# Second attention: diagonal blocks of a quad copied by Pool, and the keys' low parts made by Pool

## The chip, the cores and the metric

The kernel runs on one core of a Trainium2 chip. The metric is the time of one execution on the device in microseconds (us), as the median of several runs. The engines are PE (TensorE), DVE (VectorE), ACT (ScalarE), Pool (GpSimd) and SP (SyncE, which only issues DMA copies here). DMA copies can be issued by SP and by Pool.

## The reference, cut to what matters

Two transformer layers on x of shape 2 x 1024 x 128 in fp32. The second layer's attention has 16 heads of 64 and no mask:

```python
q = hidden_states @ Wq                        # (2, 1024, 1024): 16 heads of 64
k, v = jnp.split(hidden_states @ Wkv, 2, axis=-1)
scores = jnp.einsum('bid,bjd->bij', q, k) * scale
probs = jax.nn.softmax(scores, axis=2)
out = jnp.einsum('bij,bjd->bid', probs, v)    # then heads joined, @ Wo + bo
```

Before it come a causal attention and a spectral layer, after it a layer of experts; these three are not changed.

## The kernel before, in words

`full_attention` works in 16 steps, one for each pair of heads and each of the two batches. A step has 16 units: two blocks of queries (`qb`) of 512, two heads, four tiles of 128 queries. A unit is one tile of queries against all 1024 keys. The engines run through the same units, each with its own loop over `u`, and meet at semaphores:

- PE computes the scores of unit u + 2 into one of three slots (L876, L877). A product of two fp32 numbers is split into parts: keys and queries are kept as a high part and a low part (the remainder).
- DVE takes the row maximum (L950), ACT the exponential (L1049, into `probs`), and DVE transposes `probs` in blocks of 32 x 32 into `turned` (L960).
- Four units are a quad. The transposition only turns the 32 x 32 blocks in themselves. To bring each block to its place in `probsT`, a quad needs 16 moves of 32 partitions x 1024 elements, one for each pair (a, c) of a band of 32 partitions of the source and one of the destination. All are DMA copies of 128 KB: SP issues those of a = 0, 1 (`place_quad`, L829), Pool those of a = 2, 3 (`place_part_of_quad`, L1094). Where a = c, the source and the destination lie on the same 32 partitions. `turned` has two buffers and `probsT` three.
- The values product (`values`, L889) of a block of 8 units needs both of its quads landed, and starts 12 units after the block began, that is at units 12 and 4 of a step. The quads of a step are called 3, 7, 11 and 15 here, by their last unit.

Beside this runs the projection for the next step in six pieces (`PIECE_AT`: units 2, 4, 6, 11, 9, 15), through one bank of PSUM, `side`: two halves of the keys (pieces 0, 1), two of the queries (2, 3), two of the values. ACT takes the high part of a piece (L1030). The low part of the keys is made by DVE from PSUM (L969). For the queries ACT copies the bank to an SBUF tile named `copy`, of which there is one (L1035), and Pool subtracts (L1102); ACT's next copy waits until Pool has read the last one. SP then copies the keys of each half to the other 64 partitions (`copy_keys`, L820), four DMA copies. In SP's queue these stand ahead of the quads: half 0, quad 3, half 1, quad 7. In Pool's queue the order is the low parts of pieces due, then the quad.

Of the kernel before, what the change touches and what calls it, by code (L numbers as in the profile page):

```python
# [665 lines left out]
class FullPlan:  # L666
# [16 lines left out]
    VALUES_AT = [[], [], [], [], [0, 1, 2], [3, 4, 5], [6, 7], [], [], [], [], [], [0, 1, 2], [3, 4, 5], [6, 7], []]  # L683
    LOAD_AT, SPLIT_AT = 7, 8

    def unit(self, u):

        s, i = divmod(u, self.PER_STEP)
        qb, i = divmod(i, self.PER_BLOCK)
        return s, qb, i // TPB, i % TPB  # L690
# [34 lines left out]

    def low_on_pool(self, n):

        return self.KEYS <= n < self.QK

    def copies(self, s, n):  # L730

# [15 lines left out]
def full_attention(nc, T, name, bias_row, wo):  # L747
    plan = FullPlan()
# [5 lines left out]
    with ExitStack() as ctx:  # L754
# [21 lines left out]
        v_products, v_taken, keys_in = sem("v_products"), sem("v_taken"), sem("keys_in")  # L776
        scores_ready, max_ready, probs_ready = sem("scores_ready"), sem("max_ready"), sem("probs_ready")
        turned_ready, quad_in = sem("turned_ready"), [sem(f"quad_in{i}") for i in range(plan.RING)]
        quad_in_pool = [sem(f"quad_in_pool{i}") for i in range(plan.RING)]
        values_done, inv_ready, wide_ready = sem("values_done"), sem("inv_ready"), sem("wide_ready")  # L780
        spread_ready, spread_taken, attn_ready = sem("spread_ready"), sem("spread_taken"), sem("attn_ready")
# [25 lines left out]
        @block.sync  # L807
        def _(sp):
            def load_weights(g):
                if g >= 2:  # L810
                    sp.wait_ge(v_taken, (2 * (g - 2) + 2) * (plan.PIECES - plan.QK))
                    sp.wait_ge(w_lo_ready, g - 1)
                sp.dma_start(w[g % 2][:], T["l1_w"][g]).then_inc(w_in[g % 2], 16)

            def copy_keys(s, half):
                columns = slice(half * HALF, (half + 1) * HALF)
                sp.wait_ge(k_taken, plan.KEYS * s + half + 1)
                for h, rows in enumerate(HALVES):
                    for part in (k_hi, k_lo):
                        sp.dma_start(part[HALVES[1 - h], s % BATCH, h, columns].bitcast(F32),  # L820
                                     part[rows, s % BATCH, h, columns].bitcast(F32)).then_inc(keys_in, 16)

            def place_quad(m):
                sp.wait_ge(turned_ready, QUAD * (m + 1))
                if m >= plan.RING:
                    sp.wait_ge(values_done, (m - plan.RING) // L1_PER + 1)
                for a in range(2):
                    for c in range(4):
                        sp.dma_start(in_place(m, a, c), as_turned(m, a, c)).then_inc(quad_in[m % plan.RING], 16)  # L829

            for half in range(QB):
                copy_keys(0, half)
            for u in range(U):
                if (g := plan.weights_at(u, plan.LOAD_AT)) is not None:
                    load_weights(g)
                if (made := plan.piece_at(u)) is not None and made[1] < QB:
                    copy_keys(*made)
                if u % QUAD == QUAD - 1:
                    place_quad(u // QUAD)

        @block.tensor
        def _(pe):
# [37 lines left out]
            def values(n, k):  # L880
                s = n // QB
                if k == 0:
                    for m in (L1_PER * n, L1_PER * n + 1):
                        pe.wait_ge(quad_in[m % plan.RING], 128 * (m // plan.RING + 1))
                        pe.wait_ge(quad_in_pool[m % plan.RING], 128 * (m // plan.RING + 1))
                    pe.wait_ge(v_taken, (plan.PIECES - plan.QK) * (s + 1))
                    wait(pe, attn_ready, n)
                for h, rows in enumerate(HALVES):
                    last = nc.tensor.matmul(out_ps[rows, :], v[:, s % BATCH, k, rows],  # L889
                                            probsT[:, (L1_PER * n + h) % plan.RING, :, k, :], start=k == 0, stop=k == KT - 1)  # L890
                if k == KT - 1:
                    last.then_inc(values_done, 1)
# [51 lines left out]
        @block.vector  # L944
        def _(dve):
            def maximum(u):
                dve.wait_ge(scores_ready, u + 1)
                i = u % plan.PER_STEP
                wait(dve, probs_ready, u - plan.PER_STEP + 1)
                nc.vector.tensor_reduce(neg_max[:, i:i + 1], scores[:, u % plan.SLOTS, :], axis=AX.X, op=ALU.max,  # L950
                                        negate=True).then_inc(max_ready, 1)

            def turn(u):
                m, t = divmod(u, QUAD)
                dve.wait_ge(probs_ready, u + 1)
                if t == 0 and m >= plan.TURNED:
                    before = m - plan.TURNED
                    dve.wait_ge(quad_in[before % plan.RING], 128 * (before // plan.RING + 1))
                    dve.wait_ge(quad_in_pool[before % plan.RING], 128 * (before // plan.RING + 1))
                nc.vector.transpose(turned[:, m % plan.TURNED, :, :, t, :],  # L960
                                    probs[:, u % plan.PROBS, :].rearrange("p (k c i) -> p c k i", c=4, i=32)).then_inc(turned_ready, 1)

            def low(s, n, bank):
                columns, is_key = piece(n)
                b = s % BATCH
                dve.wait_ge(qk_hi, L1_PER * (plan.QK * s + n + 1))
                for h, rows in enumerate(HALVES):
                    if is_key:
                        last = nc.vector.tensor_tensor(k_lo[rows, b, h, columns], bank[rows, :],  # L969
                                                       k_hi[rows, b, h, columns].bitcast(F32), ALU.subtract)  # L970
                    else:
                        last = nc.vector.scalar_tensor_tensor(q[HALVES[1 - h], b, h, columns], bank[rows, :], L1_SCALE,
                                                              q[rows, b, h, columns].bitcast(F32), ALU.mult, ALU.subtract)
                last.then_inc(k_taken if is_key else q_taken, 1)

            def invert(n):
                dve.wait_ge(probs_ready, plan.PER_BLOCK * (n + 1))
                wait(dve, wide_ready, n)
                nc.vector.reciprocal(inv[:], sums[:, n % 2, :]).then_inc(inv_ready, 1)

            def divide(n):
                dve.wait_ge(values_done, n + 1)
                dve.wait_ge(spread_taken, n + 1)
                wait(dve, mix_ready, n)
                nc.vector.tensor_tensor(attnT[:], out_ps[:], inv_sb[:], ALU.mult).then_inc(attn_ready, 1)

            def add_mix(n):
                dve.wait_ge(mix_ready, n + 1)
                dve.wait_ge(x_biased, 1)
                s, qb = divmod(n, QB)  # L990
                first = s % BATCH * KT + qb * TPB
                tiles = slice(first, first + TPB)
                nc.vector.tensor_tensor(T["x"][:, tiles, :], T["x"][:, tiles, :], side[:].rearrange("p (t d) -> p t d", d=P),
                                        ALU.add).then_inc(mix_added, 1)

            for n in range(plan.QK):
                if not plan.low_on_pool(n):
                    low(0, n, first_bank(n))
            maximum(0)
            for u in range(plan.END):  # L1000
                n, i = divmod(u, plan.PER_BLOCK)
                if u + 1 < U:
                    maximum(u + 1)
                if u < U:
                    turn(u)
                if i == 1 and 1 <= n <= plan.BLOCKS:
                    invert(n - 1)
                if (n := plan.divide_at(u)) is not None:
                    divide(n)
                if (n := plan.add_at(u)) is not None:  # L1010
                    add_mix(n)
                if 0 < u <= U and (made := plan.piece_at(u - 1)) is not None and made[1] < plan.QK and (
                        not plan.low_on_pool(made[1])):
                    low(*made, side[:])
# [66 lines left out]
        def _(pool):  # L1081
# [6 lines left out]
            def place_part_of_quad(m):  # L1088
                pool.wait_ge(turned_ready, QUAD * (m + 1))
                if m >= plan.RING:  # L1090
                    pool.wait_ge(values_done, (m - plan.RING) // L1_PER + 1)
                for a in (2, 3):
                    for c in range(4):
                        nc.gpsimd.dma_start(in_place(m, a, c), as_turned(m, a, c)).then_inc(quad_in_pool[m % plan.RING], 16)  # L1094

            def low(s, n):
                columns, is_key = piece(n)
# [470 lines left out]
```

## Time and profile before

| | |
|---|---|
| median of 3 runs | 1509.79 us (1506.97 to 1510.02) |
| the profiled execution, its own time | 1505.26 us |
| its span, first to last instruction | 1503.5 us |
| busy, share of the span | PE 86%, DVE 83%, ACT 54%, Pool 31% |
| mean granted TensorE clock | 0.943 of full speed |

The profile is of one execution. Shares of busy time are averages over stages with different limits; the second attention is one stage of several, so it is read by itself below.

### The profile page before, as it was taken

How to read it: one execution, taken by the hardware profiler on the slowest of the kernel's cores; microseconds unless marked ns; L12 is line 12 of the kernel's file. 1: busy time of each engine (PE TensorE's matmuls, PEld its weight loads, DVE VectorE, ACT ScalarE, POOL GpSimd, SP SyncE). 2: the span in 40 equal slices, each digit the busy share in tenths (PEclk: the TensorE clock that was granted, in tenths of full speed). 3: DMA queues.
4: the chain of work that ended last, by engine and by line, in shares of the span. 5: the costliest groups of instructions: out<-in, count | busy, mean ns of one | idle time of the engine just before them, and what ended most of it. 6: DMA issues, size and time to landing. Idle time of an engine off the chain costs nothing. (4 is left out here: it accounts for less than half of the span.)

```text
span 1503.5 us, 20234 instructions
## 1 busy us (share of the span) xinstructions
PE 1296.5 (86%) x6408; PEld 783.9 (52%) x6408; DVE 1244.5 (83%) x2059; ACT 815.9 (54%) x1356; POOL 472.5 (31%) x733
## 2 busy tenths in 40 slices
PE   6999999995678888889888888989887569999998
PEld 3444444444444545445454544545453358888886
DVE  6878878825589988899888989898987469999998
ACT  2166666651556656565556646565553236566665
POOL 4312121211344434444444435543343001111110
PEclk9989999976689999999999999999999669999999
DMA  6601000000188877888888887887877139666762
GB/s 190 231 30 30 30 30 30 2 1 1 43 212 216 202 183 191 204 201 205 197 203 207 200 191 188 209 218 186 198 196 192 45 74 186 154 156 146 162 150 70
DMA packets 82090, 216.54 MB, mean 144 GB/s; under 512 B 22080, under 2 KB 31936, under 8 KB 77824
## 3 DMA queue, kind: packets, MB, share of 16 engines
q1 hardware_dynamic: 57264, 148.04, 39.7%
q0 software_dynamic: 24576, 67.14, 18.9%
q8 instruction: 52, 0.85, 0.2%
q14 instruction: 54, 0.44, 0.1%
q10 hardware_dynamic: 144, 0.07, 0.0%
HBM read 54.07 MB, written 9.96 MB: 43 GB/s over the span
## 5 line engine op out<-in xcount | busy, mean ns | idle before, releaser
L1049 ACT ACTIVATE a_probs<-a_scores,a_neg_max 128x1024 f32<-128x1024 f32 x256 | 284.7, 1113 | 189.4 <-DVE a_neg_max L950 188.6
L950 DVE TENSOR_REDUCE a_neg_max<-a_scores 128x1 f32<-128x1024 f32 x256 | 308.6, 1205 | 67.0 <-PE a_scores L877 65.9
L1094 POOL DMA_DIRECT2D a_probsT<-a_turned x512 | 248.6, 493 | 284.9 <-DVE a_turned L960 235.8
L960 DVE STREAM_TRANSPOSE a_turned<-a_probs 128x1024 f32<-128x1024 f32 x256 | 315.3, 1232 | 26.8 <-ACT a_probs L1049 13.7
L889 PE MATMUL a_out_ps<-a_probsT,a_v 128*64 128x512 f32 x1024 | 255.0, 631 | 54.9 <-DMA a_probsT<-a_turned 53.6
L876 PE MATMUL a_scores<-a_k_hi,a_q 128*128 128x512 f32 x512 | 219.8, 429 | 26.0 <-ACT a_probs L1049 22.1
L579 ACT ACTIVATE a_probsT<-a_slots 128x1024 f32<-128x1024 f32 (+1 forms) x192 | 153.4, 810 | 113.1 <-PE a_slots L401 111.7
L877 PE MATMUL a_scores<-a_k_lo,a_q 128*128 128x512 f32 x512 | 205.0, 400 | 0.0
L889 PEld LDWEIGHTS a_out_ps<-a_probsT,a_v 128*64 128x64 f32 x1024 | 73.6, 143 | 188.1 <-issue 188.1
L876 PEld LDWEIGHTS a_scores<-a_k_hi,a_q 128*128 128x128 f32 x512 | 98.6, 193 | 95.5 <-ACT a_probs L1049 41.3
L1368 ACT ACTIVATE silu<-gate 128x512 f32<-128x512 f32 x132 | 79.0, 599 | 100.1 <-PE gate L1324 100.1
L1102 POOL TENSOR_TENSOR a_q<-a_copy,a_q 64x512 fp32r<-64x512 f32 x64 | 81.5, 1273 | 151.8 <-ACT a_copy L1035 148.9
L1397 POOL TENSOR_TENSOR moe_w_lo<-moe_w,moe_w_hi 128x384 fp32r<-128x384 f32 x33 | 42.6, 1292 | 275.2 <-ACT moe_w_hi L1363 275.2
L1424 DVE TENSOR_TENSOR h_lo<-h,h_hi 128x512 fp32r<-128x512 f32 x132 | 113.7, 862 | 0.1
L877 PEld LDWEIGHTS a_scores<-a_k_lo,a_q 128*128 128x128 f32 x512 | 98.9, 193 | 16.1
L1408 DVE TENSOR_TENSOR gated<-silu,up 128x512 f32<-128x512 f32 x132 | 89.4, 678 | 8.3 <-ACT silu L1368 4.8
L513 DVE TENSOR_REDUCE a_partial<-a_slots 128x2 f32<-128x1024 f32 x64 | 77.2, 1221 | 19.2 <-PE a_slots L389 19.2
L401 PE MATMUL a_slots<-a_q,a_k 64*128 64x512 f32 (+3 forms) x384 | 86.4, 449 | 7.2 <-DVE a_wide L523 5.4
L415 PE MATMUL a_out_ps<-a_probsT,a_v 128*32 128x512 f32 (+3 forms) x768 | 88.1, 532 | 5.1 <-ACT a_out_sb L590 3.9
L638 POOL TENSOR_SCALAR_AFFINE_SELECT a_probsT<-a_probsT 128x512 f32<-128x512 f32 x64 | 40.6, 635 | 161.7 <-ACT a_probsT L579 161.7
L1419 DVE TENSOR_TENSOR h<-gated,moe_comb 128x512 f32<-128x512 f32 x128 | 87.3, 682 | 2.6 <-DMA moe_comb<-comb_dram 2.6
L1373 ACT ACTIVATE h_hi<-h 128x512 fp32r<-128x512 f32 x132 | 82.7, 626 | 6.0 <-DVE h L1419 5.8
(193 smaller groups left out, 2201.7 us busy)
## 6 DMA issues: line engine op xcount, KB each, us to landing
a_probsT<-a_turned POOLq DMA_DIRECT2D x512, 128.0 KB, 4.5
a_probsT<-a_turned SPq DMA_DIRECT2D x512, 128.0 KB, 4.3
moe_comb<-comb_dram SPq DMA_DIRECT2D x64, 512.0 KB, 6.4
a_k_hi<-a_k_hi SPq DMA_DIRECT2D x64, 128.0 KB, 2.9
a_k_lo<-a_k_lo SPq DMA_DIRECT2D x64, 128.0 KB, 3.1
moe_w<-moe_w_dram SPq DMA_DIRECT2D x33, 192.0 KB, 4.7
a_q<-stacks_dram SPq DMA_DIRECT2D x32, 128.0 KB, 2.7
a_k<-stacks_dram SPq DMA_DIRECT2D x8, 512.0 KB, 3.9
```

Of the source, the lines that this page charges most:

```text
L415: last = nc.tensor.matmul(out_ps[rows_of(h), q0:HALF], v[:, s % 2, kt, rows_of(h)], probsT[:, i % plan.RING, h, 0:HALF - q0], start=kt == ...
L579: nc.scalar.activation(probsT[:, i % plan.RING, p::2, 0:n], slots[:, slot_of[False, b], :, 0:n], ACT.Exp).then_inc(exp_taken, 1)
L876: nc.tensor.matmul(out, rows, k_hi[:, s % BATCH, h, c:c + HALF], start=True, stop=False)
L877: last = nc.tensor.matmul(out, rows, k_lo[:, s % BATCH, h, c:c + HALF], start=False, stop=True)
L889: last = nc.tensor.matmul(out_ps[rows, :], v[:, s % BATCH, k, rows], probsT[:, (L1_PER * n + h) % plan.RING, :, k, :], start=k == 0, stop= ...
L950: nc.vector.tensor_reduce(neg_max[:, i:i + 1], scores[:, u % plan.SLOTS, :], axis=AX.X, op=ALU.max, negate=True).then_inc(max_ready, 1)
L960: nc.vector.transpose(turned[:, m % plan.TURNED, :, :, t, :], probs[:, u % plan.PROBS, :].rearrange("p (k c i) -> p c k i", c=4, i=32)).th ...
L1049: nc.scalar.activation(probs[:, u % plan.PROBS, :], scores[:, u % plan.SLOTS, :], ACT.Exp, bias=neg_max[:, j:j + 1], accum_out=sums[:, n % ...
L1094: nc.gpsimd.dma_start(in_place(m, a, c), as_turned(m, a, c)).then_inc(quad_in_pool[m % plan.RING], 16)
L1408: nc.vector.tensor_tensor(gated[:, u % 2, :], silu[:, u % 2, :], up[:, u % 2, :], ALU.mult).then_inc(gated_ready, 1)
L1419: nc.vector.tensor_tensor(h[:, u % 3, :], gated[:, u % 2, :], comb[:, c % COMB, g * HALF:(g + 1) * HALF], ALU.mult).then_inc(h_ready, 1)
L1424: nc.vector.tensor_tensor(h_lo[:, u % H, :], h[:, u % 3, :], h_hi[:, u % H, :].bitcast(F32), ALU.subtract).then_inc(h_lo_ready, 1)
```

## The change

Of the 16 moves of a quad, the four with a = c become `tensor_copy` on Pool, counted by the semaphore `band_kept`. The other twelve stay DMA copies, listed in `AWAY`: the first eight are issued by SP, the last four by Pool. Pool issues its DMA copies first, then makes its four copies and waits for them. The low parts of the keys are made as those of the queries were: `low_on_pool` is now true for pieces 0 to 3, so ACT copies each piece to `copy` and Pool subtracts; DVE has no low parts any more.

```diff
+    AWAY = [(a, c) for a in range(4) for c in range(4) if a != c]
+    BY_SYNC = 8
...
     def low_on_pool(self, n):
-        return self.KEYS <= n < self.QK
+        return n < self.QK
...
+        band_kept = sem("band_kept")
...
             def place_quad(m):
...
-                for a in range(2):
-                    for c in range(4):
-                        sp.dma_start(in_place(m, a, c), as_turned(m, a, c)).then_inc(quad_in[m % plan.RING], 16)
+                for a, c in plan.AWAY[:plan.BY_SYNC]:
+                    sp.dma_start(in_place(m, a, c), as_turned(m, a, c)).then_inc(quad_in[m % plan.RING], 16)
...
             def values(n, k):
...
-                        pe.wait_ge(quad_in_pool[m % plan.RING], 128 * (m // plan.RING + 1))
+                        pe.wait_ge(quad_in_pool[m % plan.RING], 64 * (m // plan.RING + 1))
+                        pe.wait_ge(band_kept, 4 * (m + 1))
...
             def turn(u):
...
-                    dve.wait_ge(quad_in_pool[before % plan.RING], 128 * (before // plan.RING + 1))
+                    dve.wait_ge(quad_in_pool[before % plan.RING], 64 * (before // plan.RING + 1))
+                    dve.wait_ge(band_kept, 4 * (before + 1))
...
             def place_part_of_quad(m):
...
-                for a in (2, 3):
-                    for c in range(4):
-                        nc.gpsimd.dma_start(in_place(m, a, c), as_turned(m, a, c)).then_inc(quad_in_pool[m % plan.RING], 16)
+                for a, c in plan.AWAY[plan.BY_SYNC:]:
+                    nc.gpsimd.dma_start(in_place(m, a, c), as_turned(m, a, c)).then_inc(quad_in_pool[m % plan.RING], 16)
+                for a in range(4):
+                    nc.gpsimd.tensor_copy(in_place(m, a, a), as_turned(m, a, a)).then_inc(band_kept, 1)
+                pool.wait_ge(band_kept, 4 * (m + 1))
```

## Rows read from the trace of the kernel before

**Rows 1.** Windows: second attention; busy us per engine, clock, DMA share, GB/s
```profile
470.00:1130.00 660.00, 572.21 (x2587) 318.40 (x2587) 582.60 (x580) 383.93 (x669) 294.67 (x510) 0.98 0.82 200
```
**Rows 2.** Groups by line, 470 to 1130 us: busy, mean ns, idle before
```profile
L950 DVE TENSOR_REDUCE a_neg_max<-a_scores 128x1 f32<-128x1024 f32 x222 | 267.7, 1206 | 50.8 <-PE a_scores L877 49.8
...
L889 PE MATMUL a_out_ps<-a_probsT,a_v 128*64 128x512 f32 x874 | 217.9, 632 | 42.5 <-DMA a_probsT<-a_turned 41.9 <-issue 0.5
L1094 POOL DMA_DIRECT2D a_probsT<-a_turned x448 | 217.4, 493 | 236.2 <-DVE a_turned L960 187.3 <-issue 44.6 <-POOL a_q L1102 4.1
...
L1102 POOL TENSOR_TENSOR a_q<-a_copy,a_q 64x512 fp32r<-64x512 f32 x56 | 71.3, 1274 | 137.4 <-ACT a_copy L1035 134.9
...
L969 DVE TENSOR_TENSOR a_k_lo<-a_side,a_k_hi 64x512 fp32r<-64x512 f32 x52 | 35.0, 673 | 6.0 <-ACT a_k_hi L1030 5.7
...
L1035 ACT ACTIVATE a_copy<-a_side 128x512 f32<-128x512 f32 x28 | 16.7, 597 | 0.7
```
**Rows 3.** Who waited (us, times): for SP's quad copies, then for Pool's
```profile
  PE a_out_ps L889: 33.9, 19
...
  PE a_out_ps L889: 8.1, 7
```
**Rows 4.** Timeline of PE: starts of values products, each with its wait
```profile
674.05 2.80 PE L889 MATMUL a_out_ps<-a_probsT,a_v 128*64 128x512 f32 x12 [0.31 <-DMA a_probsT<-a_turned]
...
695.98 2.79 PE L889 MATMUL a_out_ps<-a_probsT,a_v 128*64 128x512 f32 x12 [1.25 <-DMA a_probsT<-a_turned]
...
722.23 2.79 PE L889 MATMUL a_out_ps<-a_probsT,a_v 128*64 128x512 f32 x12 [3.07 <-DMA a_probsT<-a_turned]
```
**Rows 5.** Timeline of the step from 684 us: start, length, engine
```profile
693.91 1.19 ACT L1030 ACTIVATE a_k_hi<-a_side 64x512 fp32r<-64x512 f32 x2
...
700.06 7.37 SPq L829 DMA_DIRECT2D a_probsT<-a_turned  x8
...
707.47 0.59 SPq L820 DMA_DIRECT2D a_k_hi<-a_k_hi  x1
...
710.20 1.25 DVE L960 STREAM_TRANSPOSE a_turned<-a_probs 128x1024 f32<-128x1024 f32 x1 [0.81 <-ACT a_probs L1049]
...
710.71 6.18 SPq L829 DMA_DIRECT2D a_probsT<-a_turned  x8
...
712.07 3.90 POOL L1094 DMA_DIRECT2D a_probsT<-a_turned  x8 [0.30 <-POOL a_q L1102]
```
**Rows 6.** Timeline of the step ahead of it
```profile
648.37 1.35 DVE L969 TENSOR_TENSOR a_k_lo<-a_side,a_k_hi 64x512 fp32r<-64x512 f32 x2
...
662.29 5.08 SPq L829 DMA_DIRECT2D a_probsT<-a_turned  x7
```
**Rows 7.** Groups of Pool in other stages: nearest rows to a copy
```profile
L644 POOL COPY a_inv_wide<-a_inv 128x512 f32<-128x512 f32 x16 | 9.8, 609 | 75.8 <-DVE a_inv L532 75.8
...
L602 POOL MEMSET a_flat<- 128x1024 f32 x1 | 1.0, 951 | 16.3 <-POOLq L64 16.3
...
L606 POOL MEMSET a_strip<- 128x512 f32 x1 | 0.5, 524 | 0.0
```
**Rows 8.** The last quad: SP's issue, the DMA engines meanwhile (window), PE's wait
```profile
1159.89 6.87 SPq L829 DMA_DIRECT2D a_probsT<-a_turned  x8
...
1166.00:1168.00 2.00, 0.00 (x0) 0.00 (x0) 0.00 (x0) 0.00 (x0) 0.00 (x0) 0.50 1.05 236
...
1170.79 7.43 PE L889 MATMUL a_out_ps<-a_probsT,a_v 128*64 128x512 f32 x24 [9.14 <-DMA a_probsT<-a_turned]
```
**Rows 9.** Timeline of the stage's start: first high parts, Pool's pairs, first scores
```profile
385.68 2.49 ACT L1030 ACTIVATE a_k_hi<-a_scores 64x512 fp32r<-64x512 f32 x4 [2.81 <-PE a_scores L855]
...
390.21 2.60 POOL L1102 TENSOR_TENSOR a_q<-a_copy,a_q 64x512 fp32r<-64x512 f32 x2 [6.27 <-ACT a_copy L1035]
...
393.58 2.57 POOL L1102 TENSOR_TENSOR a_q<-a_copy,a_q 64x512 fp32r<-64x512 f32 x2 [0.78 <-ACT a_copy L1035]
...
396.25 0.77 PE L876 MATMUL a_scores<-a_k_hi,a_q 128*128 128x512 f32 x1 [3.88 <-POOL a_q L1102]
```

## Prediction

> **What bounds the kernel now.** I read the page for the shares, then the windows of the second attention, its groups by line, who waits for the quad copies, the timeline of one whole step engine by engine, and the ends of the stage. The stage runs from about 385 us [rows 9] past 1171 us [rows 8], over half of the span, and no engine is full in it: PE and DVE are both at 87 to 88%, Pool at 45%, the DMA engines at 0.82 of their time [rows 1]. PE and DVE alternate: DVE waits 49.8 us for scores, and PE waits 41.9 us for quads [rows 2], the largest wait of PE in the stage. The first copies of the unit loop are at the start of a step of 16 units, which takes about 48 us: the same wait came at 674.05 in one step and at 722.23 in the next [rows 4].
>
> Which copies does PE wait for? Mostly SP's eight: 33.9 us are put down to them and 8.1 us to Pool's eight [rows 3]. That alone would say that taking work from Pool's queue does nothing. But the last quad of the stage, which runs with no other traffic, shows that the two queues share one limit. SP starts it at 1159.89 and PE goes on at 1170.79, 10.9 us later; in between the DMA engines are at 1.05 of their time and move 236 GB/s [rows 8]. Sixteen copies of 128 KB are 2.10 MB, which is 8.9 us at that rate, and the remaining 2.0 us are start and landing. So the bytes of the quad set the landing, and not the queue on which they were issued.
>
> **The change, part by part.**
>
> *Four of sixteen copies leave the DMA engines.* 4 x 0.131 MB / 236 GB/s = 2.2 us less per quad [rows 8]. A lone quad lands after 8.7 us instead of 10.9. SP still issues eight; Pool issues four, 4 x 0.49 = 1.95 us instead of 3.9 [rows 2].
>
> *Four Pool copies of 32 x 1024 per quad.* No row shows one. Pool's COPY of 128 x 512 takes 0.609 us, a fill of 512 elements 0.524 and one of 1024 elements 0.951 [rows 7]. Bounds: 0.95 (a fill of that length) and 1.22 (two of the short copies). I take 0.609 + (0.951 - 0.524) = 1.04, as the copy differs from the fill by a constant in this reading. For 32 partitions instead of 128 I count no discount, as no row shows one. A quad then holds Pool for 1.95 + 4 x 1.04 + 0.30 for the wait on its own copies (the gap after its subtraction [rows 5]) = 6.4 us.
>
> Here a rule speaks against the change. The row gives 1.19 ns per element for a plain copy, 0.609 / 512 [rows 7]. The Trainium skill, GPSIMD Engine Reference, section 3.1 (Elementwise), gives about 2.6 cycles per element for this engine and keeps elementwise work on VectorE; at the page's 1.2 GHz that is an estimated 2.2 us a copy, 11 us a quad, and with 56 us of Pool in a step of 48 some 120 us more in all. By the rows a copy, with one operand, takes less than half as long per element as the subtraction with two, 1.274 / 512 = 2.49 ns [rows 2]. The sum goes by the row; the dear copy is a rival below, worked out from rows.
>
> *The keys' low parts move to Pool.* DVE loses two pairs per step, 4 x 0.673 = 2.7 us; ACT gains two copies of 0.597; Pool gains two pairs of 2.55 [rows 2]. Pool per step: 4 x 6.4 + 4 x 2.9 (pair and gap) = 37 us of 48, so it is not the bound by its sum. But the order counts. Pool now does low 0, quad 3, low 1, low 2, quad 7 in a row, and three others wait on it: ACT, whose single buffer `copy` must be read before the next copy (and the next exponential is queued behind it); SP, which copies the keys of a half after its low part and has the quads queued behind them; and, through `turned_ready` and `quad_in`, DVE.
>
> I replay the step that begins at 684 us [rows 5]. ACT ends the high part of key half 0 at 695.10; its new copy ends at 695.70; Pool's low 0 runs 695.8 to 698.4; quad 3 runs 698.7 to 705.1; low 1 runs to 707.7. ACT's copy for low 2 must wait until then, so it ends at 708.4 and the exponential behind it at 709.4. DVE's transposition that needs it started at 710.20: 0.8 us in hand, which are gone when a Pool copy takes 1.24 us. SP: keys of half 0 from 698.4 instead of 697.0, quad 3 from 700.95; eight issues at 6.18 us (the row at 710.71) end at 707.1; keys of half 1 from 707.7 to 710.3, weights, quad 7 at 710.95. It was 710.71: 0.25 us later. With 2.2 us fewer bytes quad 7 lands 1.95 us earlier, and PE, which waits 3.07 us there [rows 4], starts 1.95 earlier. Pool's own part of quad 7 ends near 717.5 and does not decide.
>
> In the step before it [rows 6] DVE's low 0 starts at 648.37. There Pool's low 1 ends at 661.0, SP's keys at 663.55, and quad 7 starts 1.25 us later than at 662.29. It lands 0.95 us earlier. PE waited only 0.31 us there, but the wait of 1.25 us at the other half of a step (695.98 [rows 4]) also goes, since quad 15 has nothing ahead of it, so PE arrives early enough to use the 0.95. That second wait and DVE's 2.7 us give nothing beyond this: Pool's and SP's row of work from low 0 to quad 7 is late next and takes them up.
>
> Mean of the two steps 1.45 us; keys are made in 15 steps: -21.8 us. With a Pool copy of 0.95 us it is 1.8 a step, with 1.22 it is 0.7.
>
> *The first step.* Four lows now go through the one buffer `copy` in turn, where two did. The pace of one is 3.37 us (Pool's pairs start at 390.21 and 393.58 [rows 9], with ACT's copy between). From the first high part, half of 2.49 us after 385.68, the lows start at 387.7, 391.0, 394.4, 397.8, and the last ends at 400.4, where PE started its scores at 396.25 on the same wait [rows 9]: +4.2 us. Nothing hides it. *The last quad*, alone: -2.2 us.
>
> **Sum.** -21.8 - 2.2 + 4.2 = -19.8 us. The profiled execution took 1505.26 us with a span of 1503.5; it lies 4.5 us (0.3%) under the median of the runs, 1509.79. So 1485.5 on its own scale, and 1490 on that of the runs.
>
> **The rivals.**
>
> *SP sets the pace.* Slower. If SP's issue, 7.37 us for eight [rows 5], and not the bytes, sets the landing, four copies fewer shorten nothing, and SP's later keys remain: quad 7 starts 0.8 us later in the one step and 1.85 in the other (as above with 7.37 for 6.18). 1.3 x 15 + 4.2 = +24: 1534. For it: rows 3. Against it: 236 GB/s at a full share in the lone quad [rows 8], and 0.59 us an issue for the keys [rows 5], so SP can issue faster than it does under load. The Trainium skill, DMA: Bandwidth & Descriptors, "Issuing engines are not separate DMA queues", says that all issuers share the same 16 engines and that several issuers save issue time alone. The lone quad agrees, at 236 GB/s. It decides if quad 7's landing after SP's first issue stays at 11.5 us. Chance 0.09.
>
> *Pool becomes the bound.* Slower. Each 0.1 us more per copy costs 0.4 us a step in the row low 0, quad 3, low 1. 1.45 - 4 x (copy - 1.04) falls to the 0.13 us a step that pay for the two ends at 1.37 us a copy: from there it is slower. If a copy were as dear per element as the subtraction (1.274 / 512 x 1024 = 2.55 us [rows 2]), a quad would take 12.5 us, a step of Pool 61 us against 48, and the kernel 13 x 15 = 195 us more: about 1705. For it: no row has this copy. Against it: 0.609 us for 512 elements. Chance 0.13, most of it at 1510 to 1560. The rule of the Trainium skill quoted above speaks for this rival.
>
> *More than forecast.* Pool's spans are rough. If its four copies, each on another band, overlap, and SP's issues fall toward 0.6 us with the lighter load, quad 7 lands as early as PE can use it: 3.07 + 0.5 in the one step, 0.31 + 1.2 in the other, some 2.6 us a step, -39 + 2.0 = -37, and with a shorter wait in the other half -45: 1465. Against: pairs on different partitions run one after the other, 2.57 us for two [rows 9]. Chance 0.15.
>
> *Hidden.* The waits taken away come back as ACT's wait on Pool: within 3 us, 1510. A copy of about 1.3 us would do it. Chance 0.08.
>
> **How the numbers follow.** Forecast 0.55, with its own range 1478 to 1501: copies of 1.22 us give -11 + 2 = -9, and 1.95 us in every step with cheap copies gives -31. About 0.2%, 3 us, is what a measurement of this kernel can tell from no change; the three runs spread by 3 us. Faster 0.68 (forecast and more, less a little at the edge), same 0.10, slower 0.22. The range 1460 to 1515 takes in more-than-forecast, hidden and the near end of Pool's rival, and leaves out SP's and Pool's dear ends, about 0.2.
>
> **What would show it.** Pool rows of 32 x 1024 at 1.0 to 1.2 us, a Pool share of the stage near 0.8; PE's wait for quads under 20 us, DVE's transposition without one; DMA share from 0.82 to near 0.65; a new wait of ACT's copy on Pool's subtraction under 1 us a step; PE's first scores 4 us later after the projections; steps of 46.5 us. Wrong if Pool's copies take over 1.37 us, if quad 7 still lands 11 us after SP starts it, or if ACT stands behind Pool for more than 1.5 us a step.

## The result and the profile after

The changed kernel takes 1467.56 us (median of 4 runs, 1465.38 to 1468.98), the kernel before on the same chip 1509.9. The ratio is 0.9722, with a 95% interval of 0.9705 to 0.974: faster by 42 us, where 20 were forecast. A second set of runs on another chip gave 1468.32 against 1503.33, ratio 0.9762 [0.9728, 0.9795], 35 us. So the direction held and the size did not: the gain is about double.

The windows of the second attention in the changed kernel, columns as in [rows 1]:

```profile
470.00:1130.00 660.00, 585.96 (x2677) 327.30 (x2675) 566.80 (x548) 404.81 (x710) 496.63 (x578) 0.99 0.64 162
```

Pool went from 45 to 75% and the DMA engines from 0.82 to 0.64. PE is at 89%, DVE at 86%. The groups by line of the same stretch (busy, mean ns, idle before and what ended it), against [rows 2]:

```profile
L954 DVE TENSOR_REDUCE a_neg_max<-a_scores 128x1 f32<-128x1024 f32 x229 | 275.4, 1202 | 61.6 <-PE a_scores L880 61.2
...
L1100 POOL COPY a_probsT<-a_turned 32x1024 f32<-32x1024 f32 x233 | 241.0, 1035 | 12.4
L893 PE MATMUL a_out_ps<-a_probsT,a_v 128*64 128x512 f32 x928 | 219.5, 604 | 10.8 <-issue 9.7 <-DMA a_probsT<-a_turned 1.1
...
L1040 ACT ACTIVATE a_copy<-a_side 128x512 f32<-128x512 f32 x53 | 31.7, 597 | 13.1 <-POOL a_k_lo L1109 12.1
```

PE's idle time ahead of the values products (L889 before, L893 here) fell from 42.5 us to 10.8. The profile puts 9.7 of the 10.8 down to `issue`, but each of these waits ends 0.30 to 0.33 us after the last DMA copy of its quad has landed, as the waits put down to the DMA copies do, so all of it is still a wait for quads. A Pool copy takes 1.035 us. DVE waits longer for scores than before (61.2 us against 49.8), although it has less to do: something else now holds the row of work. The waits of the same stretch (us in total, times, longest) name the candidates:

```profile
DVE a_turned L965 <- ACT a_probs L1054: 23.0, 14, 4.3
PE a_side L909 <- ACT a_copy L1040: 14.0, 13, 3.7
ACT a_copy L1040 <- POOL a_k_lo L1109: 12.1, 13, 3.5
...
SPq L824 <- POOL a_k_lo L1109: 118.3, 26, 8.5
```

The step that answers to [rows 5], in the timeline of Pool, SP and DVE:

```profile
681.53 2.62 POOL L1109 TENSOR_TENSOR a_k_lo<-a_copy,a_k_hi 64x512 fp32r<-64x512 f32 x2 [4.37 <-ACT a_copy L1040]
684.44 1.98 POOL L1098 DMA_DIRECT2D a_probsT<-a_turned  x4 [0.29 <-POOL a_k_lo L1109]
686.46 4.32 POOL L1100 COPY a_probsT<-a_turned 32x1024 f32<-32x1024 f32 x4
690.86 2.62 POOL L1109 TENSOR_TENSOR a_k_lo<-a_copy,a_k_hi 64x512 fp32r<-64x512 f32 x2
694.25 2.61 POOL L1109 TENSOR_TENSOR a_q<-a_copy,a_q 64x512 fp32r<-64x512 f32 x2 [0.77 <-ACT a_copy L1040]
...
686.69 6.33 SPq L832 DMA_DIRECT2D a_probsT<-a_turned  x8
693.51 0.50 SPq L824 DMA_DIRECT2D a_k_hi<-a_k_hi  x1
...
696.68 5.90 SPq L832 DMA_DIRECT2D a_probsT<-a_turned  x8
...
695.24 1.25 DVE L965 STREAM_TRANSPOSE a_turned<-a_probs 128x1024 f32<-128x1024 f32 x1 [1.50 <-ACT a_probs L1054]
```

Low 0, quad 3, low 1 and low 2 stand in a row on Pool without a gap longer than 0.8 us. SP issues the keys of half 1 only after low 1 has ended at 693.48, and quad 7 behind them. DVE's transposition now waits 1.5 us for the exponential that stands behind ACT's copy. PE starts the values behind that quad at 706.09 without a wait; before, it waited 3.07 us there [rows 4]. In other steps a wait of up to 1.54 us is left at this place:

```profile
659.72 2.80 PE L893 MATMUL a_out_ps<-a_probsT,a_v 128*64 128x512 f32 x12 [1.15 <-issue]
```

For comparing kernels I use the **length of a step**: from the first to the 31st reciprocal of the stage, divided by 15. The unchanged part ahead of the stage varies too much between traces for spans to do (last section). Before it is 47.78 us, after 45.82, and 45.81 in the second trace.

### The profile page after: what moved, and what is told of

Its sections match the earlier page's. It is cut to its first block and busy times, and to the rows that moved or that the text cites. A ratio compares the mean times of both kernels' runs of the same rounds, so it can differ in the third digit from the quotient of the medians.

```text
span 1464.9 us, 20430 instructions
## 1 busy us (share of the span) xinstructions
PE 1276.4 (87%) x6408; PEld 775.6 (53%) x6408; DVE 1198.8 (82%) x1995; ACT 830.4 (57%) x1388; POOL 697.5 (48%) x797
## 5 line engine op out<-in xcount | busy, mean ns | idle before, releaser
L1100 POOL COPY a_probsT<-a_turned 32x1024 f32<-32x1024 f32 x256 | 264.8, 1035 | 13.6
L893 PE MATMUL a_out_ps<-a_probsT,a_v 128*64 128x512 f32 x1024 | 243.4, 607 | 19.0 <-issue 10.5
L1098 POOL DMA_DIRECT2D a_probsT<-a_turned x256 | 126.1, 498 | 82.5 <-DVE a_turned L965 36.8
L893 PEld LDWEIGHTS a_out_ps<-a_probsT,a_v 128*64 128x64 f32 x1024 | 67.8, 138 | 146.1 <-issue 146.1
L1109 POOL TENSOR_TENSOR a_k_lo<-a_copy,a_k_hi 64x512 fp32r<-64x512 f32 x64 | 81.8, 1277 | 76.5 <-ACT a_copy L1040 73.3
L880 PEld LDWEIGHTS a_scores<-a_k_lo,a_q 128*128 128x128 f32 x512 | 99.0, 193 | 15.9
```

Source lines behind the costliest of these rows:

```text
L880: last = nc.tensor.matmul(out, rows, k_lo[:, s % BATCH, h, c:c + HALF], start=False, stop=True)
L1100: nc.gpsimd.tensor_copy(in_place(m, a, a), as_turned(m, a, a)).then_inc(band_kept, 1)
```

## The experiments

Each experiment was timed beside the kernel before on the same chip; three chips gave medians of 1506.05, 1503.33 and 1503.69 us for it. Ratios are to these (as measured, up to 0.001 off the quotients of the medians), steps are from one profiled run each.

| kernel | us | ratio [95%] | step, us |
|---|---|---|---|
| before | 1509.9 | 1 | 47.78 |
| changed | 1467.56 | 0.9722 [0.9705, 0.974] | 45.82 |
| changed, again | 1468.32 | 0.9762 [0.9728, 0.9795] | 45.81 |
| bands alone | 1431.13 | 0.9492 [0.9457, 0.9528] | 43.56 |
| keys alone | 1548.32 | 1.0274 [1.024, 1.0308] | 49.97 |
| before, PE kept busy | 1509.09 | 1.0014 [0.9992, 1.0037] | 48.43 |
| changed, two copy buffers | 1472.36 | 0.9766 [0.9734, 0.9797] | 45.99 |
| changed, SP's keys later | 1450.38 | 0.9649 [0.9616, 0.9682] | 44.51 |
| changed, both of these | 1437.72 | 0.9564 [0.9531, 0.9597] | 44.14 |
| bands alone, SP's keys later | 1435.89 | 0.9544 [0.951, 0.9578] | 43.62 |
| bands alone, four copies put back | 1514.55 | 1.0075 [1.0049, 1.0102] | 48.77 |
| bands alone, four issues put back | 1474.59 | 0.9812 [0.9782, 0.9842] | 46.54 |
| two of the four bands alone | 1463.63 | 0.9742 [0.9707, 0.9778] | 45.69 |
| changed, both, SP issues all twelve | 1433.68 | 0.9533 [0.95, 0.9565] | 43.79 |

**The bands alone** (from the changed kernel):

```diff
     def low_on_pool(self, n):
-        return n < self.QK
+        return self.KEYS <= n < self.QK
```

> The change without its keys part: twelve copies by DMA and four by Pool, while the keys' low parts stay on DVE. Theory A (the gain comes from the bytes taken off the DMA engines; DVE's relief is taken up by Pool's and SP's row of work): 24 to 40 us under the kernel before, so within 15 us of the whole change, with PE's wait for quads gone, and the first scores not 4 us later. Theory B (DVE's 2.7 us a step are worth their time): only 10 to 20 us under the kernel before.

Measured: 1431.13 us, 75 under before; both theories were too small. The step is 4.22 us shorter. Its windows, and all waits of DVE from 470 to 1050 us:

```profile
470.00:1050.00 580.00, 538.00 (x2500) 300.72 (x2498) 554.95 (x558) 367.82 (x641) 398.60 (x485) 1.00 0.68 171
...
DVE a_neg_max L954 <- PE a_scores L880: 23.0, 28, 1.0
```

No wait of PE on a quad is left; DVE is at 96% and PE at 93%. So the keys part of the change costs time.

**The keys alone** (from the kernel before):

```diff
     def low_on_pool(self, n):
-        return self.KEYS <= n < self.QK
+        return n < self.QK
```

> The keys part alone: the keys' low parts on Pool, all sixteen moves of a quad still by DMA. Theory A: nothing gained, 4 to 20 us slower than the kernel before, since SP's keys and then quad 7 come later, Pool's eight issues stand in the same row, and the start is 4 us longer. Theory B: 15 to 30 us faster, as DVE has 2.7 us less in each of 15 steps.

Measured: slower by 42 us, a step 2.19 us longer; the first theory had the sign and too little of the size. Over 15 steps the bands give -63.3 us and the keys +32.8, together -30.5; the whole change gave -29.4. The two parts add up. (The medians' 75 and 42 us also hold what lies outside the steps.) The waits on quads in this kernel, 470 to 1050 us:

```profile
PE a_out_ps L889 <- DMA a_probsT<-a_turned: 32.5, 19, 3.4
DVE a_turned L960 <- DMA a_probsT<-a_turned: 28.5, 16, 3.2
```

DVE waited 10.2 us for quads in the same stretch of before: with Pool and SP later, it stands before its ring of turned tiles as well.

**PE kept busy ahead of the quad wait** (from the kernel before). In [rows 4] a values group takes 2.8 us, but six groups of before that follow a wait took about 4.5. Four products that the next one overwrites keep PE from standing still ahead of the wait at unit 4:

```diff
                 if k == 0:
+                    if n % 2:
+                        pe.wait_ge(attn_ready, n)
+                        for _ in range(4):
+                            nc.tensor.matmul(out_ps[:], hi[:, :P], hi[:, :HALF], start=True, stop=True)
```

> The kernel before, with four extra products of 128 x 512 ahead of PE's wait for quads in every second block (the one at unit 4 of a step); their result is overwritten and only keeps PE busy for about 1.2 us where it waited 1.2 to 1.9 us. Theory C (PE's clock falls to its lower level after some of these waits, and the products behind them take 4.49 us instead of 2.79; that is part of what the change gave beyond the forecast): 5 to 12 us faster than the kernel before although it does more work, and no group of products at unit 4 of a step over 3 us. Theory D (the slow groups have nothing to do with PE standing still): the slow groups stay, and the time is the same or up to 10 us more.

Measured: no change (1.0014). The long groups at unit 4 are gone; four remain, all at unit 12 behind waits of 2.0 to 4.1 us. The step of its profiled run is even 0.65 us longer, with the products added. What was saved at one wait was stood through at the next, so the slower groups by themselves explain no gain.

**Two buffers for ACT's copy** (from the changed kernel):

```diff
-        copy = sb("copy", [P, HALF])
+        copy = sb("copy", [P, 2, HALF])
...
-                    if plan.copies(s, n) > 1:
-                        act.wait_ge(*taken(*plan.copied_before(s, n)))
+                    if (c := plan.copies(s, n) - 1) > 1:
+                        act.wait_ge(*taken(*divmod(c - 2, plan.QK)))
```

> The whole change, with two buffers for ACT's copies instead of one, so that ACT needs not wait until Pool has read the last one. If ACT's wait on Pool (12 us in the second attention, and 14 us of PE behind it) is on the path, 8 to 16 us less than the change, some 1452 to 1460 us; if the row of SP and Pool work sets the step whatever ACT does, only the start is shorter by 2 us, some 1464 to 1468 us.

Measured: ACT's wait on Pool is gone and the start of the stage is 2.1 us shorter, but the step is 45.99. DVE waits 15.9 us in 13 times for the quad of unit 3 instead. ACT's buffer was not the hold by itself; another stood right behind it.

**The changed kernel again:**

> The changed kernel once more, on the chip of the runs beside it, to be compared with them and to see how much its unchanged first stage and its steps vary from one trace to another. It ran in 0.972 of the time of the kernel before. Every theory expects 0.968 to 0.977 again, 45.7 to 46.1 us from step to step, and Pool's low parts followed by ACT's wait of about 3.5 us in every step. If the steps' length comes out more than 0.5 us away, differences of 10 us between the other runs mean nothing.

Measured: 0.9762, a step of 45.81. The step agrees to 0.01 us between the two traces, so the tenths between the runs below mean something. ACT's copy waited 11.6 us in 12 times, 3.6 at longest: my 3.5 us "in every step" read the longest wait for the mean, which is 1.0.

**SP's keys later** (from the changed kernel; the same edit in the two runs behind it):

```diff
-                if (made := plan.piece_at(u)) is not None and made[1] < QB:
-                    copy_keys(*made)
+                if u % plan.PER_STEP == 8 and u // plan.PER_STEP + 1 < plan.STEPS:
+                    for half in range(QB):
+                        copy_keys(u // plan.PER_STEP + 1, half)
```

> The changed kernel, with one thing moved: SP issues the keys of both halves of the next step at unit 8, behind the quad of unit 7, so that its eight copies of the quad of unit 3 and of unit 7 don't stand behind Pool's low parts. Theory A: the loss of 2.2 us a step that the keys part brings by itself comes from SP's queue (118 us of waiting for Pool's low parts in the stage, 8.5 us a step). Then most of it comes back: 15 x 1.1 to 15 x 1.7, 15 to 25 us less than the changed kernel, a step of 44.2 to 44.8 us. Theory B: it comes from Pool's own order (low 0, quad, low 1, low 2, quad) and from ACT, whose next copy waits for Pool; then the quad of unit 7 still waits for Pool's four bands, ACT still waits 12 us in all, and the time falls by 0 to 5 us.

Measured: 17.9 us under the changed kernel on the same chip, 1.3 us a step, while ACT's wait on Pool stayed (12.3 us). SP's row of keys and quads is the larger part of what the keys part costs.

> The changed kernel with both: two buffers for ACT's copy, and SP's keys at unit 8. With two buffers alone ACT's wait was gone but the step stayed at 46 us, and VectorE waited for the quad of unit 3 instead. Theory A: the two holds stand one behind the other (ACT's buffer, SP's row of keys and quads); with both gone the kernel comes near the one that leaves the keys' low parts on VectorE: 25 to 35 us less than the changed kernel, steps of 43.7 to 44.3 us. Theory B: Pool's row of work itself is the hold (its bands come behind its low parts whatever the buffers); then it is no more than 8 us under the changed kernel, steps of 45.4 us or more.

Measured: 30.6 us under the changed kernel, a step of 44.14. Behind SP's row, ACT's buffer is worth 0.37 us a step, which alone it was not.

> The kernel with the bands alone (keys' low parts on VectorE; 0.949 of the time before), with SP's keys moved to unit 8 as well. There VectorE is busy for 96 percent of the stage, and SP waits 89 us for its low parts of the keys. Theory A: SP's place in the order matters only where Pool makes the low parts late; with VectorE at 96 percent at most 6 us are left to gain: 0 to 6 us less than with the bands alone. Theory B: SP's queue holds the quads in every variant; then 10 us or more less, and VectorE's share goes past 97 percent.

Measured: a step of 43.62 against 43.56, and intervals that overlap: nothing. SP's order matters only where Pool makes the keys' low parts.

**Four copies put back** (from the bands alone; `spare` is read by nothing, PE and DVE wait for `extra_in` with the quad):

```diff
+                if m > 0:
+                    pool.wait_ge(extra_in, 64 * m)
+                for a in range(4):
+                    nc.gpsimd.dma_start(spare[BANDS[a], :], as_turned(m, a, a)[:, :1024]).then_inc(extra_in, 16)
                 for a in range(4):
                     nc.gpsimd.tensor_copy(in_place(m, a, a), as_turned(m, a, a)).then_inc(band_kept, 1)
```

> The bands alone (keys' low parts on VectorE), plus four DMA copies per quad of the same bands, 128 KB each, on Pool's queue into a spare tile that nothing reads; PE and VectorE wait for them with the quad. So the DMA engines get the sixteen copies of before back, while Pool still copies the bands as well. The bands alone made a step 4.2 us shorter (43.56 instead of 47.78). Theory A: that is the bytes of four copies, in every wait on a quad. Then it goes: a step of 47.3 us or more, 56 us or more above the bands alone, no faster than the kernel before, and the DMA share of the stage is back above 0.8. Theory B: half of it is the bytes (2.2 us a quad at 236 GB/s, one late quad a step, as the prediction had it) and the rest comes from elsewhere; then a step of 45.3 to 46.3 us, 25 to 40 us above the bands alone.

Measured: 48.77 us a step, DMA share 0.79, the gain gone. Alone this proves little, as the next run shows.

**Four issues put back**: the same with `[:, :32]`.

> As the run with the four copies of 128 KB put back, but each copies only 32 of the 1024 columns (4 KB): Pool's four issues and the waits are there, the bytes are not (16 KB per quad). Theory A (the bytes): within 8 us of the bands alone, a step of 43.5 to 44.1 us. Rival: Pool's issues (1.95 us a quad), not the bytes, are what the bands part saved; then a step of 46 us or more, 35 us or more above the bands alone.

Measured: 46.54. The first theory's number failed and the rival's came out. But the rival's reason did not, as PE's longest wait, 470 to 1050 us, shows:

```profile
PE a_out_ps L895 <- POOL a_probsT L1107: 27.6, 14, 4.2
```

PE waits for Pool's own band copies, which stand behind eight issues instead of four and end 2.1 to 3.3 us later after a quad's last turning; that tells of no issue saved by the bands part, where before no band was copied by Pool. It does show that Pool's bands, unnoticed in the other runs, are close behind the DMA copies: four more issues of Pool per quad cost 3.0 us a step. The bytes, at equal issues, are 48.77 - 46.54 = 2.2 us a step, probably a lower bound, since PE waits for Pool's late bands in either case.

The DMA copies themselves settle it. From SP's first issue of a quad to the landing of the last copy into `probsT`, that is to the moment its semaphore is raised, it takes, on average over the quads that start between 470 and 1050 us, 10.89 us before, 8.85 with these four issues put back, 8.41 with the bands alone and 10.40 with the 128 KB copies put back. Before and this run have the same sixteen issues, eight on each queue, and differ in the bytes of four of them: that is 2.04 us of landing. The four issues are 0.44.

**Two of the four bands** (from the bands alone):

```diff
-                for a, c in plan.AWAY[plan.BY_SYNC:]:
+                for a, c in plan.AWAY[plan.BY_SYNC:] + [(2, 2), (3, 3)]:
                     nc.gpsimd.dma_start(in_place(m, a, c), as_turned(m, a, c)).then_inc(quad_in_pool[m % plan.RING], 16)
-                for a in range(4):
+                for a in range(2):
                     nc.gpsimd.tensor_copy(in_place(m, a, a), as_turned(m, a, a)).then_inc(band_kept, 1)
```

> The bands alone, but only two of the four bands of a quad are copied by Pool; the other two are moved by DMA on Pool's queue, as before. Theory A: the gain follows the bytes, two copies being half of four: a step of about 45.7 us (45.3 to 46.1), 26 to 38 us above the bands alone. Theory B: the waits on quads are gone as soon as the quad lands about 1.1 us earlier, and the other two copies bring little more: a step under 44.8 us. Theory C: nothing is gained until all four are gone: a step above 46.8 us.

Measured: 45.69, the middle of 47.78 and 43.56 (45.67). Pool's row is shorter here than with four bands, so it isn't what holds. A quad lands 9.56 us after SP's first issue, between 10.89 and 8.41. PE's starts of values products in this kernel show which waits are left:

```profile
748.07 2.79 PE L893 MATMUL a_out_ps<-a_probsT,a_v 128*64 128x512 f32 x12 [2.10 <-DMA a_probsT<-a_turned]
769.16 2.80 PE L893 MATMUL a_out_ps<-a_probsT,a_v 128*64 128x512 f32 x12 [0.42 <-issue]
794.28 2.79 PE L893 MATMUL a_out_ps<-a_probsT,a_v 128*64 128x512 f32 x12 [1.71 <-DMA a_probsT<-a_turned]
```

In before PE waits in both halves of a step, about 1.25 us at unit 4 (695.98) and up to 3.07 at unit 12 (722.23) [rows 4]; from 470 to 1050 us these are 16.1 us at unit 4 and 22.0 at unit 12. With two copies fewer the wait at unit 4 is nearly gone (1.1 us) and the one at unit 12 is left (20.5); with four fewer both are gone. What that is worth is worked out in the next section.

**SP issues all twelve** (from the changed kernel with two buffers and the later keys; PE and DVE wait for 192 on `quad_in` and no more on `quad_in_pool`):

```diff
-    BY_SYNC = 8
+    BY_SYNC = 12
```

> The changed kernel with two buffers for ACT's copy and SP's keys at unit 8 (1437.7 us, a step of 44.14), and with all twelve DMA copies of a quad issued by SP, so that Pool issues none. Theory A: what is left against the bands alone (0.5 us a step) is Pool's row of work, which gets 1.95 us a quad shorter: a step of 43.2 to 43.7 us, 6 to 14 us less, under the bands alone if it reaches 43.4. Theory B: SP's issues under load, 0.8 us each, set the landing when there are twelve: a quad then lands later than with two queues, a step of 44.6 us or more.

Measured: 43.79, just above the first theory's range and far from the second's: without Pool's four issues a step is 0.35 us shorter. From SP's first issue a quad lands after 9.49 us on average, against 9.41 with two queues in the run behind it (two buffers, later keys). For quads 11 and 15, where Pool is not late, one queue is slower: 9.63 and 9.33 us against 8.63 and 8.61. The Trainium skill, DMA: Bandwidth & Descriptors, "Issuing engines are not separate DMA queues", says that all issuers share the same engines. This run agrees so far: a quad's twelve issues take SP 7.7 us, and no wait of PE on a quad is left. The windows, and PE's longest wait, from 470 to 1050 us:

```profile
470.00:1050.00 580.00, 539.59 (x2502) 300.19 (x2499) 520.74 (x504) 380.51 (x667) 361.81 (x326) 1.00 0.75 171
...
PE a_side L857 <- DVE x L997: 20.7, 26, 0.8
```

No version beat the bands alone, which beat the changed kernel too: 5.1% under before.

## Why the prediction was right in direction and half the size

**Right in the main: the bytes of a quad set its landing.** A quad's last copy lands 10.89 us after SP's first issue before and 8.50 in the changed kernel: 2.4 us, where 2.2 were predicted. The rival in which SP sets the pace needed quad 7 to stay at 11.5 us; it went from 11.18 to 8.58. SP's eight issues get shorter with the bytes as well: 6.78 us on average before, 6.31 with fourteen copies, 5.49 with the bands alone, 5.54 with Pool's four issues put back but not their bytes, 6.61 with the bytes. The queue is not nothing, though: the same twelve copies take 9.49 us when SP issues all of them and 8.41 in the bands alone.

**Right: Pool's copy.** 1.035 us against 1.04; quad 3 holds Pool from 684.44 to 690.86, 6.42 us against 6.4. Pool's own rival starts at 1.37 us and did not come. The Trainium skill, GPSIMD Engine Reference, section 3.1 (Elementwise), gives its 2.6 cycles per element for `tensor_tensor`, as the floor of two inputs; the prediction's estimate of 2.2 us put them on a copy, which has one. The trace agrees with the difference: the copy takes 1.035 us for 1024 elements, 1.01 ns each, the subtraction 1.276 us for 512, 2.49 ns each.

**Right: the replay of the first of the two steps.** In the step of [rows 5] Pool's and SP's row of work came out within 0.16 us at every point but two, counted from the end of quad 15's turning (684.63 before, 670.29 after): SP's eight issues of quad 3 ended 0.27 us later than replayed, Pool's quad 7 0.32. PE's values at unit 12 start 1.80 us earlier where 1.95 was said. In the step ahead of it [rows 6] they start 1.59 us earlier where 0.95 was said, so that replay was short. ACT's copy waits 12.1 us in 13 times, 0.8 a step, as said; DMA share 0.64; PE's quad wait 10.8 us, under the 20 that were said.

**Right: the first step.** The first scores come at 394.34, 14.73 us behind the first high part at 379.61; before it was 396.25 - 385.68 = 10.57 [rows 9]. That is +4.16 us against +4.2. The four pairs on Pool and PE's wait:

```profile
381.58 2.60 POOL L1109 TENSOR_TENSOR a_k_lo<-a_copy,a_k_hi 64x512 fp32r<-64x512 f32 x2 [3.71 <-ACT a_copy L1040]
...
391.67 2.57 POOL L1109 TENSOR_TENSOR a_q<-a_copy,a_q 64x512 fp32r<-64x512 f32 x2 [0.77 <-ACT a_copy L1040]
...
394.34 0.77 PE L879 MATMUL a_scores<-a_k_hi,a_q 128*128 128x512 f32 x1 [8.16 <-POOL a_q L1109]
```

**Nearly: the last quad.** From SP's issue to PE's start 9.15 us against 10.9 [rows 8], -1.75 where -2.2 was said:

```profile
1125.60 5.46 SPq L832 DMA_DIRECT2D a_probsT<-a_turned  x8
...
1134.75 6.92 PE L893 MATMUL a_out_ps<-a_probsT,a_v 128*64 128x512 f32 x24 [7.39 <-DMA a_probsT<-a_turned]
```

**Wrong: the price of a step.** The term "Mean of the two steps 1.45 us; keys are made in 15 steps: -21.8 us" measured 1.96 us and -29.4. Its mechanism held, its sizes did not. From one turning of quad 15 to the next a step follows SP's row of keys and quads, then PE (us, mean of 13 steps):

| stretch | before | changed | bands alone | two bands | keys alone |
|---|---|---|---|---|---|
| quad 15 turned to SP's keys of half 0 | 12.33 | 13.88 | 12.33 | 12.33 | 13.80 |
| these keys | 2.72 | 2.71 | 2.54 | 2.53 | 2.60 |
| quad 3's eight issues | 7.64 | 6.16 | 5.47 | 6.74 | 8.25 |
| to quad 7's first issue (keys of half 1) | 2.97 | 3.54 | 3.10 | 2.97 | 3.02 |
| to quad 7's landing | 11.18 | 8.65 | 8.93 | 10.01 | 11.08 |
| to PE's values at unit 12 | 0.29 | 0.44 | 0.78 | 0.33 | 0.21 |
| to the next quad 15 turned | 10.71 | 10.58 | 10.58 | 10.71 | 11.17 |

In the changed kernel quad 7 starts 0.63 us later, where the two replays give 0.75 on average; PE's values follow that start 2.38 us sooner, where 2.2 were said; and 0.13 come behind. The three errors are small, but they have one sign and the net is small too. That quad 3's eight issues take 6.18 us fits (6.16) by luck: the figure was the row of quad 7 before, and quad 3's own issues fell from 7.64 as the bytes went.

*The gain.* The bands alone gave 4.22 us a step, and the table has it at two places of SP's row: quad 3's issues are 2.17 us shorter and quad 7's landing 2.25. The prediction shortened the first by 1.2 (7.37 to 6.18) and the second by 2.2. With two bands it is 0.90 and 1.17, of 2.09 in all. The wait at unit 4 goes as well, 16.1 us from 470 to 1050 us, 1.3 a step. But SP's keys of half 0 follow quad 15 after 12.33 us with that wait (before) and without it (bands alone): it stands beside the row. Its going only lets PE reach unit 12 in time for the earlier quad 7, as the prediction used it, and that it gives "nothing beyond this" was right.

*The loss.* For the keys part the prediction counted quad 7's later start, 0.25 and 1.25 us, in which SP's shorter issues of quad 3 are already set off. The part alone costs 2.19: SP's keys of half 0 wait for Pool's low 0 and start 1.47 us later, quad 3's issues take 0.61 longer, and 0.46 come behind unit 12. In the changed kernel the keys start 1.55 later, and SP waits 0.66 more for low 1. Taking holds away one behind the other gives its shares: SP's row of keys and quads 1.31 us a step, ACT's buffer behind it 0.37, Pool's DMA issues behind that 0.35; then 0.23 is left against the bands alone. The order matters, as the buffer alone gave nothing. What relief DVE had (96% busy with the keys, 90% in the last of these runs) bought nothing, as predicted. So DVE's 96% does not show that DVE bounds the bands alone: with it at 90% and no wait for quads left either, a step is 0.23 us longer. In both PE is 93% busy and starts the values at unit 12 some 33.2 us after quad 15, whether quad 7 has landed 0.8 or 2.6 us before. That points to PE's own row, but no run changed that row.

So the rival "more than forecast" came nearest by its number, 1465: SP's issues did get shorter with the lighter load (eight take 5.74 us on average, before 6.78), and the wait in the other half did go, though it added nothing of its own. Its price of 2.6 us a step was not reached, and its other reason did not hold: four Pool copies take 4.32 us, one after the other.

**The rest.** The two profiled spans differ by 38.6 us. The 15 steps are 29.4 of it; the wait ahead of the first scores gives back 4.2, the way from there to the first reciprocal brings 1.3, the last half block 1.6 and the tail 2.2; 8.1 lie in unchanged code, 6.1 ahead of the stage and 2.0 behind it. These 8.1 us are no effect of the change that any run shows. So of the 22.5 us by which the medians lie beyond the forecast, the step's price is 7.6; 2.9 are the first and the last half block, which the sum put at nothing; 8.1 are that unchanged code, and 3.8 the distance between the profiled runs and the medians. Why the last two came out this way stays open. The second pair of medians, 35 us apart, is nearer to the stage's own 30.5.

## What to carry over

When a shared resource gets lighter, follow the one row of work that sets the period and price every place where the resource stands on it: here quad 3's issues as well as quad 7's landing. A wait beside that row, as PE's at unit 4, adds nothing to that price, however often it stands in a list of waits; its going only lets PE be there in time. Price the parts of a change one by one, as a gain and a loss in one term leave a small net on which small errors weigh much, and run each part alone: here the half that was meant to relieve an engine cost 33 us of what the other half brought. Work moved to an idle engine is dear when other queues wait behind its result in order, and moving those waits (SP's keys behind the quad) was worth more than another buffer.

## What the runs showed of the hardware

The stage ahead of this attention, which no kernel here changes, ended at different times: its first high part of the keys came at 385.68 us in before's trace, at 379.61 in after's, at 374.06 with the bands alone and between 376.5 and 385.6 in the others. One stretch of that code, the same 200 products of PE in each trace, took 47.8 us in before, 42.1 in after and 39.8 with the bands alone; the clock stands ahead of the last two numbers of a line:

```profile
309.40:357.20 47.80, 37.08 (x207) 19.51 (x199) 11.58 (x52) 18.37 (x26) 5.63 (x9) 0.66 0.00 1
310.10:352.20 42.10, 31.40 (x206) 17.33 (x198) 11.53 (x52) 18.31 (x26) 5.64 (x9) 0.76 0.01 1
305.90:345.70 39.80, 29.08 (x206) 16.66 (x198) 11.56 (x52) 18.31 (x26) 5.63 (x9) 0.81 0.00 1
```

The granted clock of this stretch was 0.66 to 0.81 in the traces, in the same code, and it differs between the two traces of the changed kernel (0.76 and 0.73). Before and after differ here by 5.7 of the 6.1 us ahead of the stage. And within the stage, before's values group at 888.21, behind a wait of 1.64 us, took 4.49 us at a granted clock of 0.62, where the group at 839.64, behind 1.23 us, took 2.80 at 1.00, the higher of the two levels (2.4 GHz):

```profile
888.21:892.70 4.49, 4.49 (x13) 1.48 (x13) 4.43 (x5) 1.20 (x2) 3.43 (x8) 0.62 0.82 204
839.64:842.44 2.80, 2.80 (x13) 0.96 (x13) 2.73 (x4) 0.91 (x3) 2.80 (x6) 1.00 0.63 135
```

The length of the wait alone does not decide: the group at 722.23, behind 3.07 us, took 2.79 [rows 4]. What does stays open.
